# The second group projected ahead through three banks, with repeated products, and a shorter attention loop

## What was changed

The loop begins at step -3. What steps -7 to -4 did for group 1 stands ahead of the loop on each engine. Its eight projections go in turn through the banks `PA`, `ST[0]` and `ST[1]`, so a product waits for the `rope` three before it. Behind each of them TensorE issues one more product of the same size, `keep_busy(1)`, into the bank `S[2]`, which nobody reads. The product with `wqk` for the first half of group 1 follows behind all eight, where it stood ahead of the eighth. The GpSimd memset is gone: VectorE sets two rows of `ysb` to -1 ahead of its other work, and ScalarE's queue copies them to the two rows of `KQ` by one transfer, ahead of group 2's latents. SP's transfers keep their order.

```diff
-FIRST, LAST = -7, STEPS + 4
+FIRST, LAST = -3, STEPS + 4
...
+    def projected(G, part, ab):
+
+        return PA if G > 1 else (PA, ST[0], ST[1])[(2 * part + ab) % 3]
...
     def chunk(n):
-        k = n - FIRST
+        k = n + 7
...
         def _(pool):
-            nc.gpsimd.memset(KQ[KROWS:P, 0, :, :].bitcast(F32), -1.0).then_inc(ones_set, 1)
-            pool.wait_ge(ones_set, 1)
...
+            for f in range(2):
+                add_k(1, f)
+            low_k(1, 0)
+            add_q(1, 0)
             for n in range(FIRST, LAST):
...
+            act.wait_ge(minus_set, 1)
+            act.dma_start(KQ[KROWS:SROWS, 0, :, :].bitcast(F32).rearrange("h s (a n) -> h (s a) n", n=T),
+                          ysb[0:SROWS - KROWS, :].unsqueeze(1).to_broadcast([SROWS - KROWS, SLOTS * PT // T, T])
+                          ).then_inc(ones_set, 16)
+            for r in range(3):
+                load_latents(2, r)
+            for f in range(2):
+                high_k(1, f)
+            high_q(1, 0)
+            full_q(1, 0)
             for n in range(FIRST, LAST):
...
-                if use:
+                if G >= 2:
                     pe.wait_ge(pa_used, use)
-                nc.tensor.matmul(PA[:], wl2[:, kd, :], stk[:, G % 2, 1 - part // 2, T * f:T * (f + 1)], start=True,
+                elif use >= 3:
+                    pe.wait_ge(pa_used, use - 2)
+                nc.tensor.matmul(projected(G, part, ab)[:], wl2[:, kd, :], stk[:, G % 2, 1 - part // 2, T * f:T * (f + 1)], start=True,
                                  stop=True).then_inc(pa_ready, 1)
...
+            def keep_busy(count):
+
+                for _ in range(count):
+                    nc.tensor.matmul(S[2][:], wl2[:, 0, :], stk[:, 1, 0, 0:T], start=True, stop=True)
...
+            for part in range(4):
+                for ab in range(2):
+                    project(1, part, ab)
+                    keep_busy(1)
+            latent_scores(1, 0)
             for n in range(FIRST, LAST):
...
-                                pe.wait_ge(ones_set, 1)
+                                pe.wait_ge(ones_set, 16)
...
         def _(dve):
+            nc.vector.memset(ysb[0:SROWS - KROWS, :], -1.0).then_inc(minus_set, 1)
             nc.vector.memset(Y[:], 0.0).then_inc(y_clear, 1)
...
+            for part in range(4):
+                for ab in range(2):
+                    rope(1, part, ab)
             for n in range(FIRST, LAST):
```

More of the change, by code:

```diff
@@ L916, in attention @@
     MXT = M[0:2 * QT, 0:P]
-    y_clear, ones_set = sem("y_clear"), sem("ones_set")
+    def projected(G, part, ab):
+        return PA if G > 1 else (PA, ST[0], ST[1])[(2 * part + ab) % 3]
+    y_clear, minus_set, ones_set = sem("y_clear"), sem("minus_set"), sem("ones_set")
     stk_in = [sem(f"stk_in{i}") for i in range(2)]
@@ L970, in _, with fill @@
         def _(sp):
+            def fill(m):
+                g, h, slot = m // HG, m % HG, m % SLOTS
+                if h == 0 and g:
+                    sp.wait_ge(kl_ready, 2 * g)
+                    sp.wait_ge(qh_ready, 2 * g)
+                    sp.wait_ge(ql_ready, 2 * g)
+                if m >= SLOTS:
+                    sp.wait_ge(st_ready, 8 * (m - SLOTS) + 8)
+                rows = slice(L * h, L * (h + 1))
+                for r, parts in enumerate((slice(KH, QH + 1, 2), slice(KH, QL + 1, 3), slice(KL, QH + 1))):
+                    sp.dma_start(KQ[L * r:L * (r + 1), :, slot, :].bitcast(F32),
+                                 dkq[rows, parts, g % 2, :].bitcast(F32)).then_inc(filled[slot], 16)
+            fill(0)
             for n in range(FIRST, LAST):
@@ L979, in _ @@
                 if 0 <= m < STEPS:
[L980 to L990, removed]
+                    fill(m)
             for m in range(STEPS - HG, STEPS):
@@ L1064, in high_k, with high_q, full_q @@
                 nc.scalar.copy(dkq[:, KH, G % 2, half], tk1[:, half]).then_inc(kh_ready, 1)
+            def high_q(G, f):
+                half = slice(T * f, T * (f + 1))
+                act.wait_ge(wq_ready, 2 * (G - 1) + f + 1)
+                nc.scalar.activation(dkq[:, QH, G % 2, half], M[:], ACT.Identity, bias=wqk_b).then_inc(qh_ready, 1)
+            def full_q(G, f):
+                half = slice(T * f, T * (f + 1))
+                nc.scalar.activation(tq2[:, half], M[:], ACT.Identity, bias=wqk_b).then_inc(qf_ready, 1)
             def load_latents(G, r):
@@ L1122, in _ @@
                     if wG is not None and i == 5:
[L1123 to L1126, removed]
+                        high_q(wG, wf)
                     if wG is not None and i == 6:
-                        half = slice(T * wf, T * (wf + 1))
-                        nc.scalar.activation(tq2[:, half], M[:], ACT.Identity, bias=wqk_b).then_inc(qf_ready, 1)
+                        full_q(wG, wf)
             for half in range(2):
@@ L1176, in project, with latent_scores @@
                     pe.wait_ge(stk_in[G % 2], 48 * (G // 2))
-                if use:
+                if G >= 2:
                     pe.wait_ge(pa_used, use)
-                nc.tensor.matmul(PA[:], wl2[:, kd, :], stk[:, G % 2, 1 - part // 2, T * f:T * (f + 1)], start=True,
+                elif use >= 3:
+                    pe.wait_ge(pa_used, use - 2)
+                nc.tensor.matmul(projected(G, part, ab)[:], wl2[:, kd, :], stk[:, G % 2, 1 - part // 2, T * f:T * (f + 1)], start=True,
                                  stop=True).then_inc(pa_ready, 1)
+            def keep_busy(count):
+                for _ in range(count):
+                    nc.tensor.matmul(S[2][:], wl2[:, 0, :], stk[:, 1, 0, 0:T], start=True, stop=True)
+            def latent_scores(G, f):
+                pe.wait_ge(q_added, 2 * (G - 1) + f + 1)
+                m_free()
+                nc.tensor.matmul(M[:], wqk, tq1[:, T * f:T * (f + 1)], start=True, stop=True).then_inc(wq_ready, 1)
+                issued["wq"] += 1
+            for part in range(4):
[3 more added lines that the diff above has]
+            latent_scores(1, 0)
             for n in range(FIRST, LAST):
@@ L1230, in _ @@
                     if slot == 2 and wG is not None:
[L1231 to L1235, removed]
+                        latent_scores(wG, wf)
                     pair = row_sums(n)
@@ L1294, in rope @@
                 dve.wait_ge(pa_ready, 8 * (G - 1) + 2 * part + ab + 1)
-                nc.vector.scalar_tensor_tensor((t1, t2)[ab][:, half], PA[:], lat_b[:, kd:kd + 1], (cosr, sinr)[ab],
+                nc.vector.scalar_tensor_tensor((t1, t2)[ab][:, half], projected(G, part, ab)[:], lat_b[:, kd:kd + 1], (cosr, sinr)[ab],
                                                ALU.add, ALU.mult).then_inc(pa_used, 1)
+            for part in range(4):
+                for ab in range(2):
+                    rope(1, part, ab)
             for n in range(FIRST, LAST):
```

## The computation

```python
q_lat = q @ q2l_w.T + q2l_b ; k_lat = k @ kv2l_w.T + kv2l_b ; v_lat = v @ kv2l_w.T + kv2l_b
q_lat = q_lat * cos + _rotate_half(q_lat) * sin          # and k_lat likewise
q_for_k = q_lat @ wqk_w.T + wqk_b
att = softmax(where(causal, q_for_k @ k_lat.T * L ** -0.5, -inf))
y = (att @ v_lat) @ l2o_w.T + l2o_b                      # then the projection cproj
```

## Baseline

| | |
|---|---|
| median of three runs | 687.94 us |
| profiled execution | 683.84 us, span 682.1 us |
| TensorE busy | 596.7 us (87%) |
| VectorE busy | 478.1 us (70%) |
| ScalarE and GpSimd busy | 368.6 and 369.5 us (54% each) |
| first product of the attention block | at 128.65 us |
| first scores of attention | at 145.51 us |

### Profiler output for the unedited kernel

How to read it: one execution, slowest core, us unless ns; L and a number is a source line. 1 busy time by engine, 2 the same in 40 slices (tenths; PEclk the granted TensorE clock), 3 DMA queues, 4 the chain that set the end, 5 groups by cost and what they waited for, 6 DMA issues and landing times. The chain is left out here.

```text
span 682.1 us, 13034 instructions
## 1 busy us (share of the span) xinstructions
PE 596.7 (87%) x3642; PEld 410.8 (60%) x3642; DVE 478.1 (70%) x1698; ACT 368.6 (54%) x912; POOL 369.5 (54%) x475
## 2 busy tenths in 40 slices
PE   5689999368999999999999999999999998499994
PEld 4568777136555555565555566555566544399993
DVE  4468764258788888877888877788776751577773
ACT  5773343125576666666667666666666663522230
POOL 4000768655566666655666646656653231277775
PEclk9789999657799999999999999999999999599997
DMA  9415964565767677666767756866665723833332
GB/s 314 145 62 172 283 198 152 126 136 125 157 161 185 154 164 157 152 146 170 194 146 168 164 134 148 211 147 152 124 138 129 172 57 156 254 28 33 32 34 26
DMA packets 51972, 99.02 MB, mean 145 GB/s; under 512 B 7072, under 2 KB 28448, under 8 KB 51648
## 3 DMA queue, kind: packets, MB, share of 16 engines
q1 hardware_dynamic: 38976, 74.91, 46.5%
q10 hardware_dynamic: 5552, 15.74, 7.2%
q0 software_dynamic: 7376, 7.55, 6.4%
HBM read 27.45 MB, written 19.87 MB: 69 GB/s over the span
## 5 line engine op out<-in xcount | busy, mean ns | idle before, releaser
L1100 ACT ACTIVATE prob<-bank 128x512 f32<-128x512 f32 (+3 forms) x512 | 206.9, 435 | 131.4 <-PE bank L1210 124.4
L1312 DVE CUSTOM_DVE_ANT_0 scratch<-bank,late 128x512 bf16<-128x512 f32 (+3 forms) x512 | 229.2, 484 | 55.1 <-PE bank L1195 54.5
L1050 POOL TENSOR_SCALAR_AFFINE_SELECT prob<-prob 128x256 f32<-128x256 f32 x256 | 103.8, 406 | 166.7 <-ACT prob L1100 166.7
L1195 PE MATMUL bank<-KQ 96*128 96x256 f32 (+2 forms) x512 | 167.7, 401 | 14.1 <-DVE mx L1312 13.1
L1195 PEld LDWEIGHTS bank<-KQ 96*128 96x128 f32 x512 | 87.3, 195 | 106.6 <-DVE mx L1312 81.7
L1210 PE MATMUL bank<-KQ 98*128 98x256 f32 (+2 forms) x512 | 142.0, 347 | 10.2 <-ACT prob L1100 9.0
L1210 PEld LDWEIGHTS bank<-KQ 98*128 98x128 f32 x512 | 92.9, 193 | 36.1 <-ACT prob L1100 27.0
L1163 PE MATMUL bank<-prob,v_all 128*9 128x256 f32 (+3 forms) x1024 | 93.0, 437 | 1.3 <-ACT ysb L1113 1.3
L1405 POOL DMA_INDIRECT out<-ye,token x38 | 59.1, 1556 | 30.4 <-issue 17.7
L1179 PE MATMUL bank<-stk,wl 96*128 96x512 f32 x120 | 53.5, 446 | 15.1 <-PEq L264 7.8
L331 POOL DMA_INDIRECT sorted_x<-xn,pos x32 | 32.5, 1017 | 52.3 <-DVEq L785 43.5
(11 more groups left out here) (169 smaller groups left out, 963.9 us busy)
## 6 DMA issues: line engine op xcount, KB each, us to landing
KQ<-dkq SPq DMA_DIRECT2D x192, 256.0 KB, 3.9
stk<-latent ACTq DMA_DIRECT2D x42, 256.0 KB, 4.5
latent<-qkH SPq DMA_DIRECT2D x8, 512.0 KB, 2.8
latent<-qkL SPq DMA_DIRECT2D x8, 512.0 KB, 4.1
x<-in_x SPq DMA_DIRECT2D x12, 256.0 KB, 5.4
sorted_x<-pad_sb POOLq DMA_DIRECT2D x10, 260.0 KB, 5.2
xs<-sorted_x SPq DMA_DIRECT2D x5, 520.0 KB, 8.4
dkq<-in_w SPq DMA_DIRECT2D x1, 2464.0 KB, 9.0
```

What stands on the lines that cost most here:

```text
L1050: nc.gpsimd.affine_select(out=diag, in_=diag, compare_op=ALU.is_ge, fill=0.0, base=0, pattern=[[0, 2], [1, P]], channel_multiplier=-1).the ...
L1100: nc.scalar.activation(prob[:, n % 4, cell, at:at + PW[j]], ST[i % 2][:, lo - q0:T - q0], ACT.Exp, scale=SCALE).then_inc(exp_done, 1)
L1195: nc.tensor.matmul(S[k % SBANKS][:, 0:w], KQ[0:KROWS, 1, m % SLOTS, T * b + P * q:T * b + P * (q + 1)], KQ[0:KROWS, 0, m % SLOTS, T * b:T ...
L1312: nc.vector.tensor_tensor_reduce(scratch[:, i % 2, 0:w], S[k % SBANKS][:, 0:w], mask[:, T - w:T], 1.0, MASKED, ALU.add, ALU.max, mx[:, m % ...
```

## A guess before measuring

Attention was taken as TensorE-bound, the stretch ahead as TensorE and VectorE taking turns; after the change the third latent load binds. First scores 2.8 us earlier: 687.94 − 2.8 = 685.1 us, range 683.2 to 686.5.

## Measured

Faster: a run takes 0.5% less time than it did.

The changed kernel takes 684.05 us (median of 20 runs, 680.61 to 689.45) where the kernel before takes 687.67 in the same session (20 runs, 683.83 to 696.43): a ratio of 0.995, 95% interval 0.9928 to 0.9973, so 1.9 to 5.0 us faster. The predicted 685.1 lies 1 us off. The way there was another than predicted, as the profile shows. A median given in this document is of all runs of a kernel; a ratio and its interval leave out the runs that lie over 1.5% above the fastest of the same kernel. The profiled execution took 683.48 us, where 681.0 was forecast.

What follows compares the result with a forecast made beforehand.

Steps and rivals of the forecast that it cites:

- The chain through the banks: Group 1's projections: pairs every 0.86 us at 1.2 GHz, eight issued by 135.5, last rope ending about 136.3 instead of 143.1.
- The `wqk` product: Ahead of group 2: can go at 136.9 after GpSimd's four operations of 1.26 us each; group 2's first rope 4.7 us earlier.
- The loads: Group 2's three latent loads: third lands at 140.4 behind the two-row transfer and binds; first rope at 141.3, gain 2.8 us.
- One place in the queue: ScalarE's queue: the two-row transfer delays the third load by 2.8 us, from 137.6 to 140.4, nothing more for later issue.
- the upper bound: Third load's landing: later issue plus a whole place, 1.05 + 3.1 us, so 141.8, leaving a gain of 1.4 us.
- The repeated products: Behind group 1's projections: cost nothing that counts if the loads are later, without that cover 0.9 us at most.
- The clock: At the first scores: 0.50 (1.2 GHz) as before, since TensorE waits for GpSimd and for the load.
- the clock stays up: Rival: repeated products carry 2.4 GHz into the loop, its two long steps become average; gain 6.4 us, 681.5; chance 0.08.
- The sum: Whole kernel: a gain of 2.8 us, 681.0 for the profiled execution and 685.1 for the median.
- The wider range: Whole kernel's time with one slow step more or one less: 682.0 to 687.3 us.

Runs made afterwards that it cites:

- the late-loads kernel: Changed kernel with GpSimd's memset for the -1 rows and no two-row transfer, ScalarE issuing the loads only after VectorE's first rope; one execution, 682.41 us.

## Afterwards

### Why the prediction was right, and where it was not

**The chain through the banks** went as worked out: one product every 0.43 us and pairs every 0.86, until the clock rose at t0 + 4.7; so the eighth was through at t0 + 6.1, where the working at 1.2 GHz had 6.9. **The `wqk` product** was put at t0 + 8.25 and came at 9.65. The step that failed counted GpSimd's four operations back to back and took ScalarE's cast between them as free; ScalarE was held in the issue of its loads until 134.27.

**The loads** were rightly named as what binds behind that; the term was mis-sized. "One place in the queue", 2.8 us, put the third landing at t0 + 11.75; it was at 13.8, beyond the upper bound, which was t0 + 13.15. The first scores therefore gained 0.74 us instead of 2.8. The working moved the landing by a place and took the issue itself at 0.35 us. The runs show that the issue is what grew most. The third load began its issue at t0 + 4.5 instead of 0.8: it was 2.2 us later since the wait for VectorE and the 1.50 us of the two-row issue stood ahead, and 1.5 us more since the load ahead of it took 1.94 us to issue instead of 0.45. From its issue it then needed 9.3 us to land instead of 8.1. Swapping the order gave back 5.3 us. How the delay divides between lateness and the two-row transfer is known only as far as the late-loads kernel tells it, and why a later issue takes longer stays open; SP issues nine transfers of 256 KB from t0 on, over 10 to 12 us, in every one of these kernels.

**The repeated products** cost nothing that counts, as said; they also bring nothing, by the run without them.

**The clock** was 0.50 at the first scores, as said. That the steps behind would be as before was wrong, to the kernel's favour by 2.5 us. The rival "the clock stays up", with 0.08, had half of it right: not the repetition carries 2.4 GHz into the loop, but the second fall inside the loop does not come. In the kernel before that fall is shown, by its five profiles without and with the products, to hang on 0.7 us of idle TensorE. Why the changed kernel escapes it is not settled: TensorE was busier ahead of the point (4.86 of 6 us against 4.41, and 4.94 to 4.95 in three of its variants), but it has the 1.01 us gap too, and the variant with the rows cut into pieces did not fall with 4.53 us. The two kernels with GpSimd's memset do fall (t0 + 33.9 and 35.2) with first scores at 12.8 and 13.6, and the one with the loads first falls for a short while (t0 + 30.8 to 34.2) with first scores at 10.9, so an early beginning alone is no protection. One thing sorts the profiles that the experiments did not test: the five with GpSimd's memset and the gap unfilled all have a fall between t0 + 33.9 and 39.0; of the seven without the memset none has, the latest in the first 60 us being the one at 30.8. Whether it is the memset, by GpSimd's work behind it, no run tells.

**The sum** of 2.8 us was met by 0.74 + 2.5: a nearly right total from two terms, both of which were off, and so met by luck. The wider range has a slip: one long step less gives 685.1 − 2.2 = 682.9 and not 682.0; the measured time lies inside either.

### What to carry to other kernels

Here 40 KB put ahead of three loads of 256 KB cost 5.3 us at the first scores, most of it by when the loads were issued: read the issue durations on the engine's queue and what that engine has to compute behind them. Where a chain is loosened, order the loads that bind it first, then judge the rest. And where the granted clock falls inside a steady loop, look for the short wait of TensorE ahead of the fall: here three products in a 1 us gap took 2.8 us off five steps by the profiles.

### What was not expected of the hardware

The issue of a 256 KB load on ScalarE's queue took 0.34 to 0.65 us when the loads went first; when they went 1.6 us later or more, two of the three took 1.3 to 2.6 us each, whether or not a small transfer stood ahead of them. A transfer of two rows (40 KB) took 1.3 to 1.5 us to issue; cut into pieces, as two transfers, it was 1.48 us for both. The clock's changes came at the same moments after t0 in two profiles of one program, to 0.1 us; in a third the first three behind t0 came about 1.5 us later (a rise at 23.5, a fall at 26.9, a rise at 33.7) and the next two 1.8 us earlier (a fall at 37.1, a rise at 47.4).
